# Preln GNN stack: node turns by DMA instead of TensorE, first norm on POOL, weight scale from a bound, new orders

## The chip, the cores and the metric

One Trainium2 chip, 8 cores. Every core runs the same program on 16 of the 128 graphs. The time is device microseconds (us) of the slowest core.

## The reference, cut to what matters

Each graph has 128 nodes of 128 features and a 128x128 adjacency. Four residual layers follow each other, each behind a layer norm and a relu. The second one (L1) is a gated graph network of five rounds with shared gate weights; most of the time goes there.

```python
h = jnp.maximum(_layernorm(x, axis=-1), 0.0)
x = x + _L0_gnn_ref(h, adj, ...)    # relu(concat(h, adj_norm @ h) @ weight + bias)
h = jnp.maximum(_layernorm(x, axis=-1), 0.0)
x = x + _L1_gnn_ref(h, adj, ...)
x = x + _L2_gnn_ref(relu_ln(x), adj, ...)   # softplus of a normalised Laplacian layer
x = x + _L3_gnn_ref(relu_ln(x), adj, ...)   # ((1 + eps) * h + adj @ h), then a two-layer MLP
# L1:
A = (adj != 0).astype(x.dtype)
for l in range(5):
    m = jnp.einsum('bnd,de->bne', h, weight[l])
    agg = jnp.einsum('bij,bid->bjd', A, m)
    h = _gru_cell(agg, h, w_ih, w_hh, b_ih, b_hh)   # r, z by sigmoid, n = tanh(i_n + r * h_n)
```

## The kernel before, in words

The 16 graphs of a core form four groups of four, and a tile of a group is 128x512. L1 is cut into 20 **steps**, one for each group and round; `STEP_GROUP` gives their order (0, 1, 0, 2, 1, 0, 3, 2, 1, 0, 3, 2, 1, 0, 3, 2, 1, 3, 2, 3). Each engine runs its own list of calls in program order, written out by hand at the end of its block; all order between engines is by semaphores. Nothing is scheduled at run time, so an instruction that waits holds back all that stands behind it on its engine.

Float32 values are split into two float16 parts (`_hi` and `_lo`) for TensorE (PE). PSUM has eight banks, named T Q R Z H X I J; `BANK_OF` says which one a use takes.

A step k of group g in round 1 or later, where `state` is kept with features on partitions:

1. `transposes(k)`, PE: four float32 transposes of `state` into bank T (`ps_T`, L762).
2. `node_high(k)`, ScalarE (ACT): `node_hi` from bank T (L652). `node_low(k)`, VectorE (DVE): `node_lo` is the rest (L429).
3. `aggregate(k)`, PE: eight matmuls `node_hi`/`node_lo` with the 0/1 `pattern` into bank Q (L849, L850).
4. `aggregate_high(k)`, ACT (L666), and `aggregate_low(k)`, DVE (L435), split the result.
5. `state_high(k)`, ACT (L662), and `state_low(k)`, POOL (L275), split `state`. PE's gates then make 18 matmuls of 128x512: `state_r/z/h` and `message_r/z/n`, three each (L826 to L828).
6. `gate_r`, `gate_z`, `gate_n` on ACT; `reset`, `candidate`, `take_new`, `update` on DVE (L441, L448, L454, L460); `keep` on POOL (L280). `update` writes the new `state`.

In round 0 `rows`, the output of the second norm, takes the place of the turned state.

Ahead of the loop stand, per group, the first norm (`statistics0` on DVE, `root0` on POOL, `normal0` on ACT, L608), L0 (`l0_turn`, `l0_products`, `l0_owns`, `l0_sum` on PE, `add_bias` on POOL, `gather` and `close0` on DVE) and the second norm. Once, the gate weights are made: five `fold` products, each copied to `wide` by ACT, their largest absolute value taken by DVE (`extreme_of_fold`, `extreme_of_hh`, `extreme_of_all`, `peak_of_row`), a power of two from it (`scales`), and the split into `w_hi` and `w_lo` (`split_high`, `split_low`). L2 and L3 run in five pieces behind the loop and partly within it. `warm` issues filler matmuls.

Of the kernel before, what the change touches and what calls it, by code (L numbers as in the profile page):

```python
# [12 lines left out]
P = 128  # L13
CORES = 8
GRAPHS = 128 // CORES
GB = 4
# [3 lines left out]
GATES = 3  # L20
# [26 lines left out]
BANK_OF = dict(l0_turn="X J X I".split(),  # L47
               l0_products="J I J X".split(),
               l0_owns="I J X I".split(),
               l0_sum="X I J X".split(),  # L50
               message_n="J I X J I X J I X J I X J I X I I J X T".split(),
               out_turn="J I I I".split(),
               lap_turn="J X J X".split(),
               l2_turn="J I Z J T".split(),
               l2_products="J J H Z H".split(),
               l2_sum="T R T I T".split(),
               mix="J H X J T".split(),
               hide0="R R H Z H".split(),
               hide1="Z J Z X R".split(),
               project="I R I J I".split())  # L60
# [46 lines left out]
def gnn_stack_kernel(nc, c):  # L107
    R_, Z_, N_ = range(GATES)
    with ExitStack() as ctx:
# [25 lines left out]
        wide = sb("wide", [P, LAYERS + 1, GATES * P])  # L135
# [3 lines left out]
        ext, top, wscale = sb("ext", [P, LAYERS + 2]), sb("top", [P, 4]), sb("wscale", [P, 1])  # L139
        peak = sb("peak", [1, 1])  # L140
# [8 lines left out]
        fold_bank = [psT, psQ, psR, psZ, psT]  # L149
        ps_row, ps_peak = psR[0:1, 0:P], psR[:, P:P + 1]  # L150
        bank_of = {use: [bank[n] for n in names] for use, names in BANK_OF.items()}

        class Norm:
# [11 lines left out]

        x_loaded, adj_loaded, adjT_loaded = (
# [5 lines left out]
        (folded, copied, fold_extremes, hh_extreme, extreme, row_made, peak_made, spread, scale_link, scales_ready,  # L172
         w_hi_done, w_lo_done) = sems(
            "folded copied fold_extremes hh_extreme extreme row_made peak_made spread scale_link scales_ready w_hi_done "
# [3 lines left out]
         l0_neigh_done, l0_own_done, l0_biased, l0_summed, l0_gathered, x1_done) = sems(  # L178
            "pattern_done row_summed row_safe row_inv_done l0_turned l0_rowsT_done l0_neigh_made l0_own_made "
            "l0_neigh_done l0_own_done l0_biased l0_summed l0_gathered x1_done")  # L180
# [23 lines left out]
        def _(sp):  # L204
# [8 lines left out]

            load_x(0)
# [5 lines left out]
            sp.dma_start(wide[:, LAYERS, :], c["hhT_in"]).then_inc(hh_loaded, 16)  # L220
# [9 lines left out]
            sp.dma_start(late_pack[:], c["late_in"]).then_inc(late_loaded, 16)  # L230
            for p, part in enumerate(PIECES):
                sp.wait_ge(out_done, p + 1)
                sp.dma_start(c["out"][:, bass.ds(part[0] * P, len(part) * P)], across(out, part)).then_inc(stored, 16)
# [3 lines left out]
        def _(pool):  # L237
# [6 lines left out]
            def root(n, parts, g):  # L244
                part = parts[g]
                if n is norm0 and g == 0:
                    pool.wait_ge(half_set, 1)
# [7 lines left out]
            def root0(g):  # L255
                root(norm0, GROUPS, g)
# [9 lines left out]

            def add_bias(g):
                pool.wait_ge(l0_own_done, g + 1)
                nc.gpsimd.tensor_tensor(graphs(across(own, GROUPS[g])), graphs(across(own, GROUPS[g])),
                                        l0_bias.to_broadcast([P, GB, P]), ALU.add).then_inc(l0_biased, 1)  # L270
# [764 lines left out]
```

## Time and profile before

| what | value |
|---|---|
| median of 3 runs | 185.27 us (184.46 to 185.34) |
| profiled execution, its own time | 185.58 us |
| its span on the slowest core | 183.0 us (cores 178.8 to 183.0) |
| busy: PE, DVE, ACT, POOL | 169.7, 155.0, 136.7, 95.9 us |
| granted TensorE clock | 0.991 to 1.000, the upper level (2.4 GHz) |

The 2.6 us between span and time lie outside the trace. PE's matmuls overlap in the records (a 512-column one is shown as 0.38 us long while the next starts 0.215 us later), so PE's busy time includes tails; its work is better read from starts.

### The profile page before, as it was taken

The numbers are of one execution on the slowest core, as the hardware profiler recorded it, in microseconds if no ns is written. First come the engines' busy times: TensorE is split into PE (matmuls) and PEld (weight loads), VectorE is DVE, ScalarE is ACT, GpSimd is POOL, SyncE is SP. The second block draws the span as 40 slices with busy tenths as digits, with TensorE's granted clock in tenths as the row PEclk, the third lists the DMA queues.
The fourth block names the chain that finished last, engine by engine and source line by source line (L and its number), as shares of the span: only waits on it lengthen the run. The fifth ranks groups of instructions, "written<-read, shape, count | busy, mean of one in ns | idle before, by whom it ended". The sixth has DMA issues, their size and how long they took to land.

```text
span 183.0 us, 3732 instructions; the slowest of 8 cores (178.8 to 183.0 us)
## 1 busy us (share of the span) xinstructions
PE 169.7 (93%) x1290; PEld 116.6 (64%) x1290; DVE 155.0 (85%) x450; ACT 136.7 (75%) x250; POOL 95.9 (52%) x103
## 2 busy tenths in 40 slices
PE   7939989998999999799999989999989999999993
PEld 7927788864445655355565546654458689887793
DVE  0348999999999999968987999999999999993942
ACT  2036789797988988496868967758769979898850
POOL 1104366339283575659984758735728273534610
PEclk9999999999999999999999999999999999999999
DMA  5999300000000000000000000000000000001021
GB/s 73 155 363 285 122 4 0 2 0 4 0 0 0 5 0 0 0 4 0 2 0 4 0 0 2 4 0 0 2 4 0 0 5 0 0 4 57 0 103 69
DMA packets 3185, 5.81 MB, mean 32 GB/s; under 512 B 480, under 2 KB 992, under 8 KB 3168
## 3 DMA queue, kind: packets, MB, share of 16 engines
q1 hardware_dynamic: 3168, 5.59, 10.9%
q8 instruction: 10, 0.16, 0.4%
q14 instruction: 7, 0.06, 0.1%
HBM read 4.54 MB, written 1.05 MB: 31 GB/s over the span
## 4 chain that ended last, share of the span: by engine, by line
DVE 38%; PE 36%; ACT 10%; issue 6%; DMA 6%; SPq 1%; DVEq 0%
DMA x<-x_in 6%; DVE norm_stats L320 4%; DVE rgate L441 3%; PE ps_T L762 3%; DVE node_lo L429 3%; PE ps_I L964 3%; DVE agg_lo L435 2%; DVE own L365 2%; PE ps_R L828 2%; PE ps_R L826 2%; PE ps_R L827 2%; DVE state L460 2%; PE ps_Z L826 2%; DVE norm_mv L326 2%; PE ps_Z L828 2%
## 5 line engine op out<-in xcount | busy, mean ns | idle before, releaser
L275 POOL TENSOR_TENSOR state_lo<-state,state_hi 128x512 f16<-128x512 f32 x20 | 23.7, 1186 | 32.8 <-ACT state_hi L662 21.6
L280 POOL TENSOR_TENSOR kept<-zgate,state 128x512 f32<-128x512 f32 x20 | 25.4, 1271 | 11.4 <-ACT zgate L677 11.3
L249 POOL TENSOR_TENSOR norm_rstd<-norm_var,minus_half 128x4 f32<-128x4 f32 (+1 forms) x18 | 17.0, 946 | 27.1 <-DVE norm_var L332 24.6
L608 ACT ACTIVATE rows<-x,norm_shift,norm_rstd 128x128 f32<-128x128 f32 x48 | 19.9, 485 | 10.3 <-POOL norm_shift L252 10.3
L320 DVE BATCH_NORM_STATS2 norm_stats<-x 128x6 f32<-128x128 f32 x64 | 14.0, 279 | 7.7 <-DMA x<-x_in 7.5
L671 ACT ACTIVATE rgate<-ps_R,brz,gscale 128x512 f32<-128x512 f32 x20 | 15.5, 777 | 6.6 <-PE ps_R L828 6.6
L677 ACT ACTIVATE zgate<-ps_Z,brz,gscale 128x512 f32<-128x512 f32 x20 | 15.6, 778 | 2.6 <-PE ps_Z L828 2.4
L666 ACT ACTIVATE agg_hi<-ps_Q 128x512 f16<-128x512 f32 x20 | 11.9, 597 | 6.0 <-PE ps_Q L850 5.9
L441 DVE SCALAR_TENSOR_TENSOR rgate<-ps_H,bhn,rgate 128x512 f32<-128x512 f32 x20 | 14.9, 745 | 1.6 <-ACT rgate L671 1.4
L435 DVE TENSOR_TENSOR agg_lo<-ps_Q,agg_hi 128x512 f16<-128x512 f32 x20 | 13.7, 685 | 1.0 <-ACT agg_hi L666 0.5
L773 PE MATMUL ps_H<-filler 128*128 128x128 f16 x196 | 13.2, 230 | 1.1 <-DVE filler L336 1.1
L773 PEld LDWEIGHTS ps_H<-filler 128*128 128x128 f16 x196 | 12.6, 104 | 1.1 <-DVE filler L336 1.1
L429 DVE TENSOR_TENSOR node_lo<-ps_T,node_hi 128x512 f16<-128x512 f32 x16 | 10.9, 684 | 2.2 <-ACT node_hi L652 2.2
L849 PE MATMUL ps_Q<-pattern,node_hi 128*128 128x128 f16 x80 | 11.1, 219 | 1.2 <-DVE agg_lo L435 1.0
L850 PE MATMUL ps_Q<-pattern,node_lo 128*128 128x128 f16 x80 | 11.1, 219 | 0.0
L762 PE MATMUL ps_T<-ident,state 128*128 128x128 f32 x64 | 9.8, 276 | 0.9 <-DVE state L460 0.8
L849 PEld LDWEIGHTS ps_Q<-pattern,node_hi 128*128 128x128 f16 x80 | 7.8, 98 | 4.2 <-DVE node_lo L429 2.7
L652 ACT ACTIVATE node_hi<-ps_T 128x512 f16<-128x512 f32 x16 | 9.6, 597 | 1.1 <-PE ps_T L762 0.8
L662 ACT ACTIVATE state_hi<-state 128x512 f16<-128x512 f32 x16 | 10.0, 630 | 0.3 <-DVE state L460 0.2
L762 PEld LDWEIGHTS ps_T<-ident,state 128*128 128x128 f32 x64 | 7.4, 141 | 3.6 <-DVE state L460 2.0
L850 PEld LDWEIGHTS ps_Q<-pattern,node_lo 128*128 128x128 f16 x80 | 7.8, 98 | 1.3
L826 PE MATMUL ps_H<-state_hi,w_hi 128*128 128x512 f16 x20 | 7.6, 379 | 1.0 <-DVE rgate L441 0.9
(273 smaller groups left out, 513.9 us busy)
## 6 DMA issues: line engine op xcount, KB each, us to landing
x<-x_in SPq DMA_DIRECT2D x4, 256.0 KB, 8.3
adjT<-adjT_in SPq DMA_DIRECT2D x4, 256.0 KB, 8.3
adj<-adj_in SPq DMA_DIRECT2D x4, 256.0 KB, 8.5
out<-hid SPq DMA_DIRECT2D x3, 256.0 KB, 2.6
fold_pack<-fold_in SPq DMA_DIRECT2D x1, 512.0 KB, 9.6
late_pack<-late_in SPq DMA_DIRECT2D x1, 448.0 KB, 9.6
out<-hid SPq DMA_DIRECT2D x2, 128.0 KB, 1.9
l_pack<-l_in SPq DMA_DIRECT2D x1, 192.0 KB, 8.5
```

Source lines behind the costliest of these rows:

```text
L249: nc.gpsimd.tensor_tensor(at(n.rstd, part), at(n.var, part), at(minus_half, part), ALU.pow)\
L275: nc.gpsimd.tensor_tensor(state_lo[g][:], state[g][:], state_hi[g][:], ALU.subtract).then_inc(state_ready, 1)
L280: nc.gpsimd.tensor_tensor(kept[g][:], zgate[g][:], state[g][:], ALU.mult).then_inc(kept_done, 1)
L320: last = nc.vector.bn_stats(n.stats[:, b, :], of(x, b))
L429: nc.vector.tensor_tensor(node_lo[g][:], across(rows, GROUPS[g]) if STEP_LAYER[k] == 0 else psT[:], node_hi[g][:], ALU.subtract).then_inc( ...
L435: nc.vector.tensor_tensor(agg_lo[g][:], psQ[:], agg_hi[g][:], ALU.subtract).then_inc(agg_split, 1)
L441: nc.vector.scalar_tensor_tensor(r[:], psH[:], bhn[:], r[:], ALU.add, ALU.mult).then_inc(reset_done, 1)
L608: last = nc.scalar.activation(of(rows, b), of(x, b), ACT.Relu, bias=n.shift[:, b:b + 1], scale=n.rstd[:, b:b + 1])
L762: last = nc.tensor.transpose(seat(ps, b), of(tile, b), ident[:])
L773: nc.tensor.matmul(psH[:, 0:P], filler[:], filler[:], start=True, stop=True)
L849: nc.tensor.matmul(psQ[:, here], node_hi[g][:, here], of(pattern, graph), start=True, stop=False)
L850: last = nc.tensor.matmul(psQ[:, here], node_lo[g][:, here], of(pattern, graph), start=False, stop=True)
```

## The change

Four edits, and new orders for all engines:

- **Turns by DMA.** From round 1 on, `transposes`, `node_high` and `node_low` are gone. Instead the SP queue issues, for each of 16 steps, one DMA transpose of `state_hi` to `node_hi` and one of `state_lo` to `node_lo` (128x512 float16 each, in four blocks). `aggregate` waits for both. In round 0 `node_low` moves from DVE to POOL.
- **First norm on POOL.** `normal0` is four POOL instructions per group in place of four on ACT; the relu moves into ACT's copy `l0_rowsT`.
- **Bounded weight scale.** The scale comes from the inputs (128 x largest `ihT` x largest `msgT`, or the largest `hhT`) and not from the folded products. DVE's five reductions over folds become two over the inputs; ACT's five copies to `wide` go; the splits read the fold from PSUM.
- **L0 bias on PE.** `add_bias` on POOL becomes four one-row matmuls per group in `l0_owns`.

```diff
+            def turn_high(k):
+                g = STEP_GROUP[k]
+                sp.wait_ge(state_hi_done, k + 1)
+                sp.dma_start_transpose(graphs(node_hi[g][:]), state_hi[g][:]).then_inc(hi_turned[g], 16)
+
+            def turn_low(k):
+                g = STEP_GROUP[k]
+                sp.wait_ge(state_ready, k + 1)
+                sp.dma_start_transpose(graphs(node_lo[g][:]), state_lo[g][:]).then_inc(lo_turned[g], 16)
...
             sp.dma_start(late_pack[:], c["late_in"]).then_inc(late_loaded, 16)
+            turn_high(2); turn_low(2); turn_high(4); turn_low(4); turn_high(5); turn_low(5); turn_high(7); turn_low(7)
...
+            def normal0(g):
+
+                pool.wait_ge(norm0.rstd_ready, g + 1)
+                for b in GROUPS[g]:
+                    last = nc.gpsimd.tensor_scalar(of(rows, b), of(x, b), norm0.mv[:, b, 0:1], norm0.rstd[:, b:b + 1],
+                                                   ALU.subtract, ALU.mult)
+                last.then_inc(norm0.rows_ready, 1)
...
+            def node_low(g):
+                pool.wait_ge(node_hi_done, g + 1)
+                nc.gpsimd.tensor_tensor(node_lo[g][:], across(rows, GROUPS[g]), node_hi[g][:], ALU.subtract).then_inc(node_ready, 1)
...
-            def extreme_of_fold(l):
-                dve.wait_ge(copied, l + 1)
-                nc.vector.tensor_reduce(ext[:, l:l + 1], wide[:, l, :], AX, ALU.max, apply_absolute_value=True)\
-                  .then_inc(fold_extremes, 1)
+            def extreme_of_fold():
+
+                dve.wait_ge(fold_loaded, 16)
+                nc.vector.tensor_reduce(ext[:, 0:1], ihT, AX, ALU.max, apply_absolute_value=True)
+                nc.vector.tensor_reduce(ext[:, 1:2], fold_pack[:, GATES * P:], AX, ALU.max, apply_absolute_value=True)\
+                  .then_inc(fold_extreme, 1)
...
+                for b in GROUPS[g]:
+                    nc.tensor.matmul(seat(ps, b), ones_row[:], l0_bias[0:1, 0], start=True, stop=False)
+                    last = nc.tensor.matmul(seat(ps, b), of(rowsT, b), l0_w[:, 0, :], start=False, stop=True)
...
+                    pe.wait_ge(hi_turned[g], 16 * STEP_LAYER[k])
+                    pe.wait_ge(lo_turned[g], 16 * STEP_LAYER[k])
...
-            warm(124); fold(0); l0_turn(0); fold(1); l0_products(0); l0_owns(0); fold(2); fold(3); l0_sum(0); fold(4)
+            warm("T", 144); l0_turn(0); warm("Q", 12); l0_products(0); l0_owns(0); l0_sum(0); warm("Z", 21)
```

The two program orders show how the loop is changed. First DVE in mid-loop, from `update(8)`, which writes `state1`, to `aggregate_low(12)`, the first use of the next round of that group. Before:

```order
L460 SCALAR_TENSOR_TENSOR state1<-ps_X,kept1 128x512
L429 TENSOR_TENSOR node_lo2<-ps_T,node_hi2 128x512
L454 SCALAR_TENSOR_TENSOR ps_J<-zgate0,ps_J 128x512
L460 SCALAR_TENSOR_TENSOR state0<-ps_J,kept0 128x512
L441 SCALAR_TENSOR_TENSOR rgate3<-ps_H,bhn,rgate3 128x512
L429 TENSOR_TENSOR node_lo1<-ps_T,node_hi1 128x512
L448 TENSOR_TENSOR ps_I<-ps_I,rgate3 128x512
L435 TENSOR_TENSOR agg_lo2<-ps_Q,agg_hi2 128x512
L423 SCALAR_TENSOR_TENSOR w_lo<-wide,wscale,w_hi 128x384
L441 SCALAR_TENSOR_TENSOR rgate2<-ps_H,bhn,rgate2 128x512
L435 TENSOR_TENSOR agg_lo1<-ps_Q,agg_hi1 128x512
```

Changed:

```order
L488 SCALAR_TENSOR_TENSOR state1<-ps_T,kept1 128x512
L476 TENSOR_TENSOR ps_J<-ps_J,rgate0 128x512
L516 TENSOR_TENSOR sums<-sums,has_sum 128x32
L518 TENSOR_SCALAR sums<-sums 128x16
L469 SCALAR_TENSOR_TENSOR rgate3<-ps_H,bhn,rgate3 128x512
L463 TENSOR_TENSOR agg_lo2<-ps_Q,agg_hi2 128x512
L476 TENSOR_TENSOR ps_X<-ps_X,rgate3 128x512
L482 SCALAR_TENSOR_TENSOR ps_J<-zgate0,ps_J 128x512
L488 SCALAR_TENSOR_TENSOR state0<-ps_J,kept0 128x512
L482 SCALAR_TENSOR_TENSOR ps_X<-zgate3,ps_X 128x512
L469 SCALAR_TENSOR_TENSOR rgate2<-ps_H,bhn,rgate2 128x512
L463 TENSOR_TENSOR agg_lo1<-ps_Q,agg_hi1 128x512
```

The three `node_lo` rows are gone from this stretch. Ten rows now stand between the state of group 1 and its next `agg_lo`, where nine stood.

Next SP's queue from its last load on. Before:

```order
L212 DMA adj<-adj_in 128x512
L206 DMA x<-x_in 128x512
L209 DMA adjT<-adjT_in 128x512
L212 DMA adj<-adj_in 128x512
L230 DMA late_pack<-late_in 128x896
L233 DMA out<-hid 128x512 x3
L233 DMA out<-hid 128x256 x2
```

Changed, the first turns (32 in all stand ahead of the stores):

```order
L245 DMA late_pack<-late_in 128x896
L222 DMA_TRANSPOSE node_hi0<-state_hi0 128x4x128
L227 DMA_TRANSPOSE node_lo0<-state_lo0 128x4x128
L222 DMA_TRANSPOSE node_hi1<-state_hi1 128x4x128
L227 DMA_TRANSPOSE node_lo1<-state_lo1 128x4x128
```

SP sat idle in the loop; now two transposes of each step wait in it, in order.

Last DVE at the start, behind the statistics of group 1's first norm (`norm0_var`). Before:

```order
L332 TENSOR_SCALAR norm0_var<-norm0_mv 128x4
L387 TENSOR_REDUCE ext<-wide 128x1
L382 TENSOR_REDUCE ext<-wide 128x1
L353 TENSOR_REDUCE sums<-adj 128x4
L356 TENSOR_SCALAR row_inv<-sums 128x4
L358 RECIPROCAL row_inv<-row_inv 128x4
L320 BN_STATS norm0_stats<-x 128x6 x4
L326 BN_AGGR norm0_mv<-norm0_stats 128x2 x4
L331 TENSOR_SCALAR norm0_minus_mean<-norm0_mv 128x4
L332 TENSOR_SCALAR norm0_var<-norm0_mv 128x4
L365 SCALAR_TENSOR_TENSOR own<-ps_X,row_inv,own 128x128 x4
L382 TENSOR_REDUCE ext<-wide 128x1
```

Changed:

```order
L376 TENSOR_SCALAR norm0_var<-norm0_mv 128x4
L416 TENSOR_REDUCE ext<-fold_pack 128x1
L417 TENSOR_REDUCE ext<-fold_pack 128x1
L422 TENSOR_REDUCE ext<-hhT 128x1
L398 SCALAR_TENSOR_TENSOR own<-ps_I,row_inv,own 128x128 x4
L427 TENSOR_REDUCE peak<-ps_R 1x3
L429 SCALAR_TENSOR_TENSOR bound<-peak 1x1
L432 TENSOR_TENSOR bound<-bound,peak 1x1
L404 SCALAR_TENSOR_TENSOR x<-own,x 128x512
```

Group 0's `gather` (its row of `own`) is now behind three reductions; the row sums of group 1 and the statistics of group 2, which stood ahead of it, come later.

## Rows read from the trace of the kernel before

**Rows 1.** The chain that ended last, by engine.

```profile
DVE 38%; PE 36%; ACT 10%; issue 6%; DMA 6%; SPq 1%; DVEq 0%
```

**Rows 2.** Busy time by stretch (count), then clock, DMA share, GB/s.

```profile
14.40:42.80 28.40, 26.98 (x237) 21.92 (x237) 27.58 (x111) 23.41 (x51) 13.85 (x17) 1.00 0.19 62
42.80:76.20 33.40, 30.53 (x192) 16.29 (x193) 32.29 (x63) 27.77 (x49) 21.09 (x19) 1.00 0.00 1
76.20:116.10 39.90, 39.38 (x245) 21.80 (x243) 35.32 (x59) 31.10 (x50) 28.82 (x24) 1.00 0.01 2
116.10:151.20 35.10, 33.58 (x257) 22.41 (x255) 34.13 (x112) 27.90 (x47) 18.71 (x19) 1.00 0.01 1
151.20:183.00 31.80, 28.78 (x237) 24.85 (x234) 21.83 (x92) 22.82 (x50) 11.53 (x18) 1.00 0.09 33
```

**Rows 3.** Timeline of DVE: updates of steps 6, 14 and 19.

```profile
79.08 0.68 DVE L460 SCALAR_TENSOR_TENSOR state<-ps_J,kept 128x512 f32<-128x512 f32 x1
...
116.11 0.69 DVE L460 SCALAR_TENSOR_TENSOR state<-ps_X,kept 128x512 f32<-128x512 f32 x1
...
150.52 0.69 DVE L460 SCALAR_TENSOR_TENSOR state<-ps_T,kept 128x512 f32<-128x512 f32 x1
```

**Rows 4.** Groups of instructions: count, busy us, mean ns, idle before.

```profile
L429 DVE TENSOR_TENSOR node_lo<-ps_T,node_hi 128x512 f16<-128x512 f32 x16 | 10.9, 684 | 2.2 <-ACT node_hi L652 2.2
L429 DVE TENSOR_TENSOR node_lo<-rows,node_hi 128x512 f16<-128x512 f32 x4 | 2.7, 680 | 0.1
L382 DVE TENSOR_REDUCE ext<-wide 128x1 f32<-128x384 f32 x5 | 2.6, 544 | 0.0
L435 DVE TENSOR_TENSOR agg_lo<-ps_Q,agg_hi 128x512 f16<-128x512 f32 x20 | 13.7, 685 | 1.0 <-ACT agg_hi L666 0.5
L662 ACT ACTIVATE state_hi<-state 128x512 f16<-128x512 f32 x16 | 10.0, 630 | 0.3 <-DVE state L460 0.2
L666 ACT ACTIVATE agg_hi<-ps_Q 128x512 f16<-128x512 f32 x20 | 11.9, 597 | 6.0 <-PE ps_Q L850 5.9
L275 POOL TENSOR_TENSOR state_lo<-state,state_hi 128x512 f16<-128x512 f32 x20 | 23.7, 1186 | 32.8 <-ACT state_hi L662 21.6 <-ACT state_hi L659 11.2
L280 POOL TENSOR_TENSOR kept<-zgate,state 128x512 f32<-128x512 f32 x20 | 25.4, 1271 | 11.4 <-ACT zgate L677 11.3
```

**Rows 5.** Timeline of PE: a gate's last matmul, a turn, the next gate.

```profile
67.41 0.38 PE L828 MATMUL ps_Z<-agg_hi,w_lo 128*128 128x512 f16 x1
...
67.62 0.60 PE L762 MATMUL ps_T<-ident,state 128*128 128x128 f32 x4
...
68.06 0.38 PE L826 MATMUL ps_H<-state_hi,w_hi 128*128 128x512 f16 x1
...
68.28 0.38 PE L827 MATMUL ps_H<-state_lo,w_hi 128*128 128x512 f16 x1
```

**Rows 6.** DMA issues: KB each, median us from issue to landing.

```profile
adj<-adj_in SPq DMA_DIRECT2D x4, 256.0 KB, 8.5
out<-hid SPq DMA_DIRECT2D x3, 256.0 KB, 2.6
...
out<-hid SPq DMA_DIRECT2D x2, 128.0 KB, 1.9
```

**Rows 7.** Timeline of the start, to the first gate matmul (merged instructions share a row).

```profile
9.58 1.65 ACT L608 ACTIVATE rows<-x,norm_shift,norm_rstd 128x128 f32<-128x128 f32 x4 [7.56 <-POOL norm_shift L252]
...
14.43 0.87 DVE L320 BATCH_NORM_STATS2 norm_stats<-x 128x6 f32<-128x128 f32 x4 [2.14 <-DMA x<-x_in]
...
15.31 1.06 PE L767 MATMUL ps_I<-l_pack,rowsT 128*128 128x128 f32 x8
...
24.12 0.16 DVE L332 TENSOR_SCALAR norm_var<-norm_mv 128x4 f32<-128x4 f32 x1
...
33.42 1.12 ACT L631 ACTIVATE w_hi<-wide,wscale 128x384 f16<-128x384 f32 x2 [0.97 <-DVE bhn L414]
...
35.24 0.38 PE L826 MATMUL ps_R<-state_hi,w_hi 128*128 128x512 f16 x1
```

More of the change, by code:

```diff
@@ L571, in _ @@
-            nonzero(1); split_low(0); nonzero(2); split_low(1); nonzero(3); sum_rows(3); gather(2); node_low(1); close0(2)
-            reset(0); candidate(0); statistics1(2); take_new(0); update(0); split_low(2); aggregate_low(1); node_low(2)
-            split_low(3); gather(3); reset(1); close0(3); aggregate_low(2); node_low(3); statistics1(3); candidate(1)
-            aggregate_low(3); reset(2); take_new(1); candidate(2); update(1); column_sums(2); take_new(2); node_low(4)
-            update(2); reset(3); aggregate_low(4); candidate(3); node_low(5); late_weights(); node_low(6); aggregate_low(5)
@@ L586, in _ @@
-            take_new(15); clip(0); update(15); keep_lapT(0); reset(16); aggregate_low(17); node_low(18); candidate(16)
-            statistics_of_rows(0); reset(17); take_new(16); candidate(17); update(16); aggregate_low(18); take_new(17)
-            leave(1); update(17); keep_lapT(1); statistics2(1); node_low(19); reset(18); clip(1); candidate(18)
-            statistics_of_rows(1); take_new(18); aggregate_low(19); update(18); add_relu(0); keep_lapT(2); leave(2)
-            statistics2(2); clip(2); statistics_of_rows(2); reset(19); candidate(19); close2(0); take_new(19); update(19)
@@ L591, in _ @@
[L591 to L594 removed]
+            constants(); statistics0(0); column_sums(0); sum_rows(0); nonzero(0); statistics0(1); extreme_of_fold()
@@ new lines, in _ @@
+            update(8); candidate(9); factors(); reset(10); aggregate_low(11); candidate(10); take_new(9); update(9)
+            take_new(10); reset(11); aggregate_low(12); update(10); late_weights(); candidate(11); reset(12)
+            aggregate_low(13); take_new(11); update(11); keep_lapT(0); candidate(12); reset(13); take_new(12)
+            aggregate_low(14); candidate(13); update(12); take_new(13); reset(14); update(13); candidate(14)
+            aggregate_low(15); take_new(14); update(14); reset(15); candidate(15); aggregate_low(16); leave(0); take_new(15)
@@ new lines, in _ @@
+            statistics2(0); update(15); clip(0); reset(16); aggregate_low(17); candidate(16); statistics_of_rows(0)
+            take_new(16); reset(17); keep_lapT(1); candidate(17); update(16); aggregate_low(18); take_new(17); leave(1)
+            update(17); statistics2(1); reset(18); clip(1); candidate(18); statistics_of_rows(1); take_new(18); update(18)
+            aggregate_low(19); leave(2); statistics2(2); reset(19); candidate(19); clip(2); take_new(19)
+            statistics_of_rows(2); update(19); add_relu(0); close2(0); leave(3); statistics3(0); statistics2(3)
@@ L613, in first_table @@
                 functions(GATE_TABLE)
-            def normal0(g):
-                norm(norm0, GROUPS, g)
             def normal1(g):
@@ L793, in spread_peak @@
                 pe.wait_ge(peak_made, 1)
-                nc.tensor.matmul(ps_peak, ones_row[:], peak[:], start=True, stop=True).then_inc(spread, 1)
+                nc.tensor.matmul(ps_peak, ones_row[:], bound[:], start=True, stop=True).then_inc(spread, 1)
             def l0_turn(g):
```

331 lines of the change are left out of this document (161 added, 170 removed).

## The prediction, made before the changed kernel was run

> **What bounds the kernel now.** I read the chain first: DVE and PE hold 38% and 36% of it, so two engines take turns as the bound [rows 1]. The busy time by stretch says where [rows 2]. I cut it at the updates of steps 0, 5 and 14 and at the end of step 19. The reader is to see that DVE is busy for 97% of the first two stretches (27.58 of 28.40 and 32.29 of 33.40 us) and of the fourth (34.13 of 35.10), while in the third PE is (39.38 of 39.90) and DVE has 4.6 us free. Behind step 19 no engine is full, PE's 28.78 us contain fillers, and the last pieces' chain sets the pace. ACT and POOL are nowhere the bound. The clock is at its upper level throughout (1.00), so no gain or loss is due from it now. The updates themselves are my milestones: step 6 at 79.08, step 14 at 116.11, step 19 at 150.52 us [rows 3]; step 0's, at 42.8, ends the first stretch.
>
> **The sum, by stretch.** For stretches in which DVE is full I compare the two program orders up to the same update and price what differs.
>
> To update(6), DVE: nine `node_low` (steps 0 to 8) are gone, 9 x 0.68 = 6.1 us [rows 4]. Five fold reductions at 0.54 become two over 384 and 640 columns, at that row's rate 0.54 + 0.91; saved 2.7 - 1.45 = 1.2. `late_weights`, `aggregate_low(8)` and `reset(7)` now stand behind this update: about 0.7 each from the `agg_lo` row's length, 2.1. Lost negations of the mean and the two added operations on the peak cancel. Together -9.4 us.
>
> From update(6) to update(14), PE: eight steps took 37.0 us, 4.63 each. A turn takes PE 0.44 us, from its first start at 67.62 to the next gate at 68.06 [rows 5]. Eight fewer give -3.5; `lap_turn(0)`, four transposes too, moves in, +0.4. Together -3.1. DVE would permit more, but it is not full there.
>
> From update(14) to update(19), DVE: cumulated over the orders, 20 `node_low` are gone by the end and 17 by update(14), so 3 x 0.68 = 2.0. `add_relu(0)`, `close2(0)` and `keep_lapT(2)` go behind update(19), 3 x 0.65; `leave(0)` comes in (four operations, about 1.1) and `keep_lapT(0)` goes out (0.6). Together -3.5. What lands behind step 19 is 1.9 us of DVE work where DVE has 10 us free; I cost it at nothing, at +1.9 if the last group's chain meets it.
>
> Sum -16.0 us.
>
> **What comes back.** First, the start. PE's first gate matmul stands at 35.24, just behind the weight split at 33.42 [rows 7]. In the changed order DVE, from the landing of group 1's x at 14.43, does 1.5 us of statistics, 1.9 of reductions, a gather, the peak, `close0` and the second norm's statistics, and ends at 21.5 where it ended at 24.28. Behind it come POOL's root, ACT's norm (1.65), `node_hi`, two splits and two copies, `state_low`: the first gate at about 29. But from there to the last gate of step 6 PE's order holds 38.2 us: 7 x 18 gate matmuls at 0.215, the distance of starts [rows 5], 27.1; six aggregates, 2.7; three turns of `rows` and of group 3's first norm, about 2.1; two folds, 0.9; and six L0 products of groups 2 and 3 at 0.9 (eight rows in 1.06 with the tail [rows 7]), 5.4. These L0 products lie inside now. 29 + 38.2 + 2.5 for the last gate, tanh and update is 69.7. DVE's queue allows 79.1 - 9.4 = 69.7 too. Two full engines that wait for each other do not both stay full: +2.5, my choice; ends 0 and 4.
>
> Second, the turns. No row shows a DMA transpose. The path from an update to the next aggregate was turn, `node_hi` (as long as an `agg_hi`), `node_lo`: 0.6 + 0.6 + 0.7 = 1.9. Now it is `state_hi` 0.63, `state_lo` 1.19 [rows 4] and a landing. The nearest landings are the stores at the quiet end, 2.6 us for 256 KB and 1.9 for 128 KB, the size of one half; the far end is a load's 8.5, which queued behind other loads [rows 6]. I take 2.6, since the second half is issued over a us after the first. The order leaves room: between update(p) and `aggregate_low(k)` of the same group stand 4.9 to 9.8 us of DVE work, mean 6.9 over 16 turns. Take off `state_hi`, `state_lo`, the aggregate (0.45), `agg_hi` (0.60) and some 0.4 of hand-offs, 3.3 in all: 1.6 to 6.5 us are left for the landing. At 2.6 only steps 5, 8 and 13 overrun (rooms 1.7, 2.1, 1.6): 0.9 + 0.5 + 1.0 = +2.4. At 1.9 the cost is under 1. While such an `aggregate` waits, all later gates wait behind it on PE, and through them ACT.
>
> VectorE: DVE Perf Modes in the Trainium skill, section The three transpose paths, gives 1309 ns for a 128x128 bf16 block by the DMA crossbar against 390 ns on TensorE, which speaks against this edit; the trace has TensorE's four in 0.60 us. By it four blocks would be an estimated 5.2 us a half, and this cost about +6 instead of +2.4. Advanced Engine Details and Errata (the Trainium skill, X-Bar Transpose) says instead that transposing DMAs are as fast as plain ones; no run here shows either.
>
> Hidden edits. ACT loses `node_high` (16 x 0.60), five copies and four norms, and was not full. POOL gains `normal0` and `node_low` and loses `add_bias`. No row has a POOL scalar operation of 128x128; between a quarter of a `kept` (0.32) and ACT's 0.41 (1.65 for four), four cost 1.3 to 1.65, so the norm takes as long as on ACT. If a piece took 0.8 the start would slip by some 1.5 us per group. PE's 16 bias matmuls cost at most 16 x 0.11 = 1.8 us, half of it in PE's 38.2 at most.
>
> So -16.0 + 2.5 + 2.4 = -11.1: the span goes from 183.0 to 171.9, and with the 2.6 outside it the time to 174.5. The profiled run (185.58) lies 0.3 above the median of 185.27, so **174.2 us**.
>
> **Rivals.**
>
> - *More hidden than I allow* (0.12): landings near 1.9 and both queues full. -16 + 1.5 gives 168.5 + 2.6 - 0.3, about 171; with the DVE bound in the third stretch too, 168.
> - *Late landings* (0.20): a turn takes about 5 us, half-way between the row ends of 1.9 and 8.5. Each round of a group then overruns its mean room of 3.6 by 1.4, and a group has four turned rounds: 5.6 in place of 2.4, and half as much again where the loss is not shared. 178 to 180. For it: the far row of 8.5. Against it: those loads were queued, these are not.
> - *The gain is eaten* (0.05): rooms overrun by 4 us a round, or the order collides; 185. Needs a landing of 7.6.
> - *SP's queue becomes the bound* (0.08), on the other side. All 32 turns go through one in-order queue. If a turn must end before the next starts and takes T, a step needs 2T. From the first turn near 39 us to the last, 16 x 2T; then 8 us for step 19 and 31.8 for the rest. At T = 4.0 (two of the 1.9 landings and handling) that is 39 + 128 + 8 + 31.8 = 206.8, 209 us. It decides from T = 3.25 on, where it gives 39 + 104 + 8 + 31.8 = 182.8, no gain. For it: nothing in rows but that issues of plain loads never overlapped with waits. Against it: the stores' 1.9. The page's 1309 ns a block, taken as occupancy, is this rival with T at an estimated 5.2.
> - *The forecast* (0.55): 170 to 178 around 174.2.
>
> **Chances and range.** Anything within 0.5% (about what a measurement of this kernel tells from no change) is "same". Faster are the first, second and last cases, 0.87, less a little for late landings that grow: 0.86. Same 0.04, from the eaten gain. Slower 0.10. The range leaves out half of the best case, the eaten gain and the queue: 168 to 181.
>
> **What would show it.** Right: no float32 turns of state on PE in rounds 1 to 4; a landing of 2 to 3 us; first gate near 29 us; update(6) near 72 us, update(14) near 107 (steps at 4.2 to 4.4 us), update(19) near 139; the rest 31 to 33 us. Wrong: `ps_Q`'s matmuls wait for the DMA at many steps, SP's issues last over 3 us, the first norm on POOL over 2 us per group, or the granted clock falls because PE has more gaps.

## The result: 1.5% slower, and the profile after

The changed kernel took 189.97 us in the median (187.26 to 191.83, 10 runs), the kernel before 185.49 beside it. The ratio is 1.0155, 95% interval [1.0113, 1.0197]: slower, outside the range. The forecast of 174.2 us was 15.8 us short. Runs in a disturbed state are left out of all ratios and of the differences in us between kernels, so there the changed kernel counts as 1.0155 x 185.5 = 188.4 us.

The spans by core, two of eight:

```profile
core 3: 181.3 us, clock 1.000
core 6: 188.1 us, clock 0.973
```

Core 3 ran at the upper level throughout and took what it took before (181.1). It is the quickest of the eight: cores 0, 1 and 5, with a clock of 0.999 or more, took 183.2 to 183.5. Four cores had the clock lowered, and the slowest sets the time. Below I read the steps on core 3 and the clock on core 7.

Core 6's chain by engine, for [rows 1]:

```profile
PE 78%; DVE 9%; issue 4%; DMA 3%; POOL 3%; ACT 3%; POOLq 0%; DVEq 0%
```

The two engines that took turns have become one. Busy time by stretch on core 3, cut at the same updates, for [rows 2] (us and count for PE, PEld, DVE, ACT, POOL; then clock, DMA share, GB/s):

```profile
14.40:40.58 26.18, 25.92 (x201) 19.30 (x201) 20.48 (x81) 14.08 (x27) 18.28 (x22) 1.00 0.23 68
40.58:78.30 37.72, 37.70 (x231) 21.40 (x229) 29.77 (x69) 29.28 (x52) 25.32 (x24) 1.00 0.18 36
78.30:114.40 36.10, 35.36 (x214) 17.93 (x213) 28.18 (x47) 25.77 (x40) 26.25 (x22) 1.00 0.29 59
114.40:147.20 32.80, 29.50 (x223) 18.92 (x221) 30.89 (x108) 23.30 (x38) 18.06 (x18) 1.00 0.14 25
147.20:181.20 34.00, 31.06 (x249) 26.52 (x249) 24.28 (x95) 23.07 (x52) 13.10 (x21) 1.00 0.09 32
```

DVE was relieved as meant, and has 8 us free in the second stretch; PE has 0.02. The first gate and the updates of steps 6, 14 and 19 on core 3, for [rows 3, 7]:

```profile
32.18 0.38 PE L850 MATMUL ps_R<-state_hi,w_hi 128*128 128x512 f16 x1
...
78.30 0.69 DVE L488 SCALAR_TENSOR_TENSOR state<-ps_J,kept 128x512 f32<-128x512 f32 x1
...
114.40 0.69 DVE L488 SCALAR_TENSOR_TENSOR state<-ps_X,kept 128x512 f32<-128x512 f32 x1
...
146.54 0.68 DVE L488 SCALAR_TENSOR_TENSOR state<-ps_J,kept 128x512 f32<-128x512 f32 x1
```

The update of step 0 stands up to 4 us apart on different cores, before and after, so I compare distances (before on core 6, whose rows are above):

| stretch | before | foretold | after, core 3 |
|---|---|---|---|
| start to first gate | 35.2 (core 3: 33.5) | 29 | 32.2 |
| first gate to update(6) | 43.8 | 43 | 46.1 |
| update(6) to update(14) | 37.0 | 35 | 36.1 |
| update(14) to update(19) | 34.4 | 32 | 32.1 |
| update(19) to the end | 32.5 | 31 to 33 | 34.8 |

Over the eight cores the first gate came at 31.2 to 35.3 us before and at 32.1 to 35.5 after, so the start gained little.

The groups that moved to POOL, for `node_lo` in [rows 4] and ACT's norm in [rows 7], and the landings, for [rows 6]:

```profile
L285 POOL TENSOR_SCALAR rows<-x,norm_mv,norm_rstd 128x128 f32<-128x128 f32 x16 | 12.9, 821 | 0.4
L334 POOL TENSOR_TENSOR node_lo<-rows,node_hi 128x512 f16<-128x512 f32 x4 | 5.1, 1265 | 5.7 <-ACT node_hi L668 5.7
...
node_hi<-state_hi SPq DMA_TRANSPOSE x16, 2.4
node_lo<-state_lo SPq DMA_TRANSPOSE x16, 2.5
```

A turned half lands after 2.4 to 2.5 us; the prediction took 2.6. The norm on POOL costs 0.82 us a graph, twice the 0.41 on ACT. What I had not priced rightly is `l0_owns`, on core 3's PE (start, length; the distance of starts is the price):

```profile
13.34 0.48 PE L837 MATMUL ps_H<-l_pack,ones_row 1*128 1x128 f32 x2
13.76 0.49 PE L838 MATMUL ps_H<-l_pack,rowsT 128*128 128x128 f32 x2
14.18 0.48 PE L837 MATMUL ps_H<-l_pack,ones_row 1*128 1x128 f32 x2
14.59 0.49 PE L838 MATMUL ps_H<-l_pack,rowsT 128*128 128x128 f32 x2
...
16.58 1.06 PE L780 MATMUL ps_I<-neigh,adjT 128*128 128x128 f32 x8
```

A bias product takes 0.41 us, and the product of all rows beside it, 0.22 where four stand in a row [rows 7], takes 0.41 too. A group's own products grew from 0.9 to 3.24 us. On core 7 the clock falls in the same place, first PE's timeline, then two stretches of it:

```profile
40.23 0.48 PE L837 MATMUL ps_X<-l_pack,ones_row 1*128 1x128 f32 x2
40.64 0.79 PE L838 MATMUL ps_X<-l_pack,rowsT 128*128 128x128 f32 x2
41.23 1.91 PE L780 MATMUL ps_H<-neigh,adjT 128*128 128x128 f32 x8
```

```profile
38.00:40.00 2.00, 2.00 (x11) 1.40 (x11) 1.97 (x5) 2.00 (x6) 0.94 (x1) 1.00 0.00 0
...
42.00:44.00 2.00, 2.00 (x11) 1.67 (x9) 0.00 (x0) 0.00 (x0) 0.00 (x0) 0.50 0.00 0
```

PE was busy throughout both stretches, yet the granted clock went from 1.00 to 0.50, from 2.4 to 1.2 GHz, and the four products behind the last pair (x8 in the records) took 1.91 us in place of 1.06.

### The profile page after: what moved, and what is told of

Same layout as the page of the kernel before. It is cut to its first block, busy times and chain, and to the rows that moved or that the text cites. A ratio compares the mean times of both kernels' runs of the same rounds, so it can differ in the third digit from the quotient of the medians.

```text
span 188.1 us, 3688 instructions; the slowest of 8 cores (181.3 to 188.1 us)
## 1 busy us (share of the span) xinstructions
PE 177.6 (94%) x1284; PEld 121.4 (65%) x1284; DVE 141.6 (75%) x424; ACT 118.3 (63%) x211; POOL 107.3 (57%) x115
## 4 chain that ended last, share of the span: by engine, by line
PE 78%; DVE 9%; issue 4%; DMA 3%; POOL 3%; ACT 3%; POOLq 0%; DVEq 0%
PE ps_R L850 4%; PE ps_Z L850 4%; PE ps_R L851 4%; PE ps_R L852 4%; PE ps_Z L851 4%; PE ps_Z L852 4%; DMA x<-x_in 3%; PE ps_Q L870 3%; PE ps_T L775 2%; PE ps_Q L871 2%; PE ps_H L850 2%; PE ps_H L852 2%; PE ps_H L851 2%; PE ps_J L780 2%; PE ps_H L780 2%
## 5 line engine op out<-in xcount | busy, mean ns | idle before, releaser
L301 POOL TENSOR_TENSOR state_lo<-state,state_hi 128x512 f16<-128x512 f32 x20 | 23.1, 1159 | 19.4 <-ACT state_hi L678 16.0
L267 POOL TENSOR_TENSOR norm_rstd<-norm_var,minus_half 128x4 f32<-128x4 f32 (+1 forms) x14 | 13.0, 925 | 23.3 <-DVE norm_var L363 17.1
L633 ACT ACTIVATE rows<-x,norm_shift,norm_rstd 128x128 f32<-128x128 f32 x32 | 13.2, 486 | 1.3 <-POOL norm_shift L270 1.3
L789 PE MATMUL ps_T<-filler 128*128 128x128 f16 x180 | 13.0, 245 | 1.0 <-DVE filler L367 1.0
L789 PEld LDWEIGHTS ps_T<-filler 128*128 128x128 f16 x180 | 12.6, 112 | 1.1 <-DVE filler L367 1.0
L285 POOL TENSOR_SCALAR rows<-x,norm_mv,norm_rstd 128x128 f32<-128x128 f32 x16 | 12.9, 821 | 0.4
L278 POOL TENSOR_TENSOR norm_rstd<-norm_var,minus_half 128x4 f32<-128x4 f32 x4 | 4.4, 1102 | 9.7 <-DVE norm_var L376 9.7
L334 POOL TENSOR_TENSOR node_lo<-rows,node_hi 128x512 f16<-128x512 f32 x4 | 5.1, 1265 | 5.7 <-ACT node_hi L668 5.7
L850 PE MATMUL ps_R<-agg_hi,w_hi 128*128 128x512 f16 x21 | 8.0, 380 | 0.3 <-DVE agg_lo L463 0.3
L656 ACT ACTIVATE rowsT<-ps_T 128x512 f32<-128x512 f32 x2 | 1.2, 593 | 11.2 <-PE ps_T L775 11.2
```

The costliest lines, as they stand in the source:

```text
L301: nc.gpsimd.tensor_tensor(state_lo[g][:], state[g][:], state_hi[g][:], ALU.subtract).then_inc(state_ready, 1)
L789: nc.tensor.matmul(ps[:, 0:P], filler[:], filler[:], start=True, stop=True)
L850: nc.tensor.matmul(ps[:], w_hi[:, layer, w_at], hi, start=start, stop=False)
```

## The experiments

The kernel before ran beside each experiment, with a median of 185.3 to 185.6 us. "Base" is the kernel of the first experiment.

**1. The bias as a product of all rows.** `l0_bias` stands in all 128 partitions, so the identity gives the same sum.

```diff
-nc.tensor.matmul(seat(ps, b), ones_row[:], l0_bias[0:1, 0], start=True, stop=False)
+nc.tensor.matmul(seat(ps, b), ident[:], l0_bias[:, 0], start=True, stop=False)
```

> The changed kernel with one edit: the bias matmul takes the 128-row identity as stationary and the replicated bias as moving operand in place of one row of ones. Theory A (the one-row stationary, alternating with a 128-row one, keeps PE from overlapping weight loads and lowers its activity): a group's L0 own products fall from 3.3 us to about 1.8, the granted clock stays at 1.00 on all cores, time 187.5 to 181 or less (ratio to before about 0.97 to 0.98). Theory B (POOL's first norm delays the start, PE's L0 products don't matter): products as slow or time within 1 us of the changed kernel's 188. Theory C (the DMA turns cost it): no change either.

Measured: 181.54 us, ratio 0.977 [0.969, 0.986]: 7 us off the changed kernel, and faster than before. The clock is at least 0.997 on every core of the profiled execution. PE, core 0:

```profile
15.50 0.39 PE L837 MATMUL ps_H<-l_pack,ident 128*128 128x128 f32 x2
15.73 0.39 PE L838 MATMUL ps_H<-l_pack,rowsT 128*128 128x128 f32 x2
15.95 0.39 PE L837 MATMUL ps_H<-l_pack,ident 128*128 128x128 f32 x2
```

Each product takes 0.22. 32 products x 0.19 are 6.1 us of the 7; the clock, at its upper level again, would be the rest.

**2. The first norm back on ACT**, in the changed kernel.

```diff
-root0(0); normal0(0); root0(1); normal0(1)   # POOL
+root0(0); root0(1)                           # POOL; ACT: normal0(0) ahead of l0_rowsT(0)
```

> The changed kernel with the first norm back on ACT (root and shift on POOL, four ACT operations a group). Theory B: the first turn of rows in L0 comes 1.5 us earlier, later groups up to 5 us earlier, time 3 us or more below the changed kernel's (ratio about 1.00 or less). Theory A: PE has the same work from its first gate matmul on and is full, so update(6) and the time move by under 1.5 us (ratio about 1.01).

Measured: 188.67 us, 1.014 [1.006, 1.022]; not told apart from the changed kernel. The slow norm on POOL is not the cause.

**3 and 4. The one-row and the 128-row bias in the kernel before**, whose orders and turns stay.

```diff
-per_graph(ps, rowsT, lambda b: l0_w[:, 0, :], GROUPS[g]).then_inc(l0_own_made, 1)
+for b in GROUPS[g]:
+    nc.tensor.matmul(seat(ps, b), ones_row[:], l0_bias[0:1, 0], start=True, stop=False)
+    last = nc.tensor.matmul(seat(ps, b), of(rowsT, b), l0_w[:, 0, :], start=False, stop=True)
```

> The kernel before with only the L0 bias moved from POOL to PE by one-row matmuls, its orders otherwise the same. Theory A: own products of a group take 3.3 in place of 1.0 us, PE gets 9 us more work, part of it in place of 64 fillers; time up by 3 to 7 us (ratio 1.015 to 1.04), perhaps with a lower clock on some cores. Theory B or C: within 1 us of before, since POOL's four adds are saved.

> The kernel before with the bias alone moved to PE, as a 128-row product (with one-row products it took 198.7 us, with the clock at 0.84 to 0.95 between 10 and 77 us on the core looked at). Theory (the one-row products cost PE 0.4 us a pair and bring the clock down): clock 1.00, pairs of 0.22 us, and the time is 184 to 189, 1.8 us of PE at most per group more in the start and no adds on POOL. Rival (any bias product in the old order costs this much, since the sums of layer 0 come late): 194 or more.

Measured: 198.69 us, 1.069 [1.061, 1.077], with one row; 187.57, 1.009 [1.006, 1.013], with 128. The form of the product is worth 11 us here. The one-row kernel is 13 us above the kernel before, where I had expected 3 to 7. Its core 3:

```profile
20.00:30.00 10.00, 9.98 (x63) 7.85 (x63) 7.40 (x34) 5.99 (x15) 2.51 (x5) 0.84 0.03 10
```

Its PE is busy for 9.98 of 10 us and gets a clock of 0.84; the kernel before has 1.00 there.

**5. What a small product costs by itself.** Base with the norm on ACT and eight one-row products in a row in the place of 22 fillers; and, apart from it, the changed kernel with the bias product over 64 rows.

```diff
-warm("X", 22); spread_peak()
+rows_alone("X", 8); spread_peak()
...
-nc.tensor.matmul(seat(ps, b), ones_row[:], l0_bias[0:1, 0], start=True, stop=False)
+nc.tensor.matmul(seat(ps, b), pick[:], l0_bias[0:64, 0], start=True, stop=False)
```

> The changed kernel with the bias as a 128-row product and the first norm on ACT, and 22 fillers ahead of the spread of the peak replaced by 8 one-row products of 128 columns in a row, with no other product between them. Norm: with the norm on POOL this kernel took 181.5 us; if the norm's engine matters no more than it did in the changed kernel (188.7 against 190.0), it takes 180 to 182; if the slower first norm (0.82 us a graph on POOL) holds the start now that PE doesn't, 178 to 180. One-row products: if their price is their own, each takes about 0.3 us here too; if it is the switching between one-row and 128-row products, eight in a row take about 0.11 us each.

> The changed kernel with the bias product over 64 rows (a 64x128 stationary tile whose first row is ones) in the place of one row. If what costs is that PE changes between tiles of fewer and of all 128 rows, each product still takes 0.41 us and the time is 187 to 190, as with one row. If it is the single row, the products take 0.22 and the time is 181 to 182.

Measured: 181.57 us, 0.980 [0.977, 0.984] (the norm's engine is again worth nothing that can be measured, though the eight products, 1.9 us, stand for 1.2 us of fillers), and 186.71 us, 1.006 [1.002, 1.009]. The eight in a row, then the 64-row pair:

```profile
17.84 2.05 PE L787 MATMUL ps_X<-l_pack,ones_row 1*128 1x128 f32 x16
19.73 0.28 PE L808 MATMUL ps_R<-bound,ones_row 1*128 1x1 f32 x2
```

```profile
13.07 0.48 PE L841 MATMUL ps_H<-l_pack,pick 64*128 64x128 f32 x2
13.49 0.49 PE L842 MATMUL ps_H<-l_pack,rowsT 128*128 128x128 f32 x2
13.91 0.49 PE L841 MATMUL ps_H<-l_pack,pick 64*128 64x128 f32 x2
```

One-row products among themselves take 1.89 / 8 = 0.24 us (x16 in the records, two for each product): neither of the prices that I had expected, but about that of 128-row ones. 64 rows beside 128 cost 0.42 each. So the price is the change between tiles of fewer and of all rows, about 0.19 us each way. TensorEngine Tiling (Array Packing) in the Trainium skill, section Key Properties, says that changing the tiling mode drains TensorE; the trace fits, at 0.19 us a change, though it shows the price and not what PE does in it. The 64-row kernel is 5 us over base and 2 us under the one-row kernel. In its profiled execution the clock stayed at 0.999 or above. Over all executions (eight cores each) the mean clock of a core was 0.985 or less in 24 of 96 cases with one row, in 7 of 80 with 64 rows (four of them in one execution at 0.82 to 0.84, the other three at 0.97) and in none of 32 in base. So the clock falls far more often with the single row, but not with it alone. Why it falls no run shows.

**6. No bias at all.** Base with the bias left out of the computation. And an f16 form of it: two f16 products of all ones times a tile whose first row holds the bias's high or low half.

```diff
-nc.tensor.matmul(seat(ps, b), ident[:], l0_bias[:, 0], start=True, stop=False)
-last = nc.tensor.matmul(seat(ps, b), of(rowsT, b), l0_w[:, 0, :], start=False, stop=True)
+last = nc.tensor.matmul(seat(ps, b), of(rowsT, b), l0_w[:, 0, :], start=True, stop=True)
```

> The changed kernel with layer 0's bias left out of the computation altogether: no bias product, nothing on POOL. It bounds what the bias costs. Theory (PE is the bound from the start on): against the 128-row form (181.5) PE has 16 x 0.22 - 16 x 0.11 = 1.8 us less in all, 0.45 a group: 180 us at least 179.5; against the changed kernel with its one-row products 9.2 us less of PE: that kernel's 190.0 minus 180 is then what the bias on PE cost. Rival (the start's other chain, DVE's fold reductions or POOL, holds the first gate): 181.5, no change.

> The changed kernel with the bias added on PE by two f16 products of 128 rows (all ones times a tile whose first row holds the bias's high, then its low half). If f16 products of 128 rows cost 0.055 us here as the fillers do, a group's own products take 0.9 + 8 x 0.055 = 1.33 us, against 1.8 in the fp32 form and 0.9 without bias, and the time lies between those two kernels (181.5 and 179.0): 180. Rival (changing the type within an accumulation costs like changing the rows did): products of 0.4 us again and 185 or more.

Measured: 178.98 us, 0.964 [0.960, 0.967], and 182.27, 0.983 [0.976, 0.990]. My expectation for the first had the old 0.11 in it; a product is 0.22, so 3.5 us of PE went, and 2.5 came through. The f16 pair costs 0.11, the product behind it 0.28, and the kernel is not told apart from base. It is no clean test of the pair: DVE also makes the two halves there, and on three cores PE waits 0.5 to 1.8 us ahead of the first pair.

**7. Bias on POOL, norm on ACT**, as both were before, in the new orders with the DMA turns: a `tensor_tensor` add behind `root0(1)`, `root0(2)`, `state_low(1)` and `state_low(2)`.

```diff
-root0(1); normal0(1); root1(0); root0(2)
+root0(1); add_bias(0); root1(0); root0(2); add_bias(1)
```

> The changed kernel with the bias added by POOL and the first norm applied by ACT, as both were before; turns by DMA and the new orders stay. Theory (the bias matmuls of one row are what the gain was lost to): nothing of it is left on PE, own products take 1.0 us per group again, the clock stays at 1.00 on every core, and with some 1.8 us less of PE per group than the kernel with the bias as a full product (181.5 us) the time is 177 to 182 us; above 180 if POOL, whose adds now stand ahead of its other work, brings the sums of layer 0 late. Rival (the new orders or the turns cost by themselves): 185 us or more.

Measured: 185.37 us, 1.001 [0.998, 1.003]: 4 us more than base, where I had expected 177 to 182. POOL, then DVE's `gather`, core 4:

```profile
41.76 1.28 POOL L289 TENSOR_TENSOR own<-own,l_pack 128x512 f32<-128x512 f32 x1
43.00 1.16 POOL L295 TENSOR_TENSOR state_lo<-state,state_hi 128x512 f16<-128x512 f32 x1
44.11 1.27 POOL L289 TENSOR_TENSOR own<-own,l_pack 128x512 f32<-128x512 f32 x1
48.08 1.02 POOL L267 TENSOR_TENSOR norm_rstd<-norm_var,minus_half 128x4 f32<-128x4 f32 x1 [2.70 <-DVE norm_var L357]
```

```profile
43.08 1.13 DVE L390 SCALAR_TENSOR_TENSOR own<-ps_H,row_inv,own 128x128 f32<-128x128 f32 x4 [1.89 <-POOL own L289]
```

The first add stands behind `node_low(1)` and `state_low(1)` in POOL's queue, DVE waits 1.89 us for it, and the root that hangs on DVE's work moves from 44.66 (base) to 48.08; update(1) comes at 53.7 for 50.4. POOL itself is idle for 2.70 us ahead of that root. So what costs is the place that I gave the adds in the queue, not POOL's load, and this doesn't say that PE is the better place in any order.

**8. The DMA turns alone**, in the orders of before, with `state_high` where `node_high` stood.

```diff
-state_high(k) ... transposes(k) ... node_high(k) ... node_low(k)
+state_high(k)   # in node_high's place; SP: turn_high(k); turn_low(k)
```

> The kernel before with only the turns by DMA from round 1 on, its orders otherwise the same (state_high stands where node_high stood on ACT). Theory A or B: turns save 16 x 0.44 us of PE and 16 x 0.68 us of DVE, though the orders were not made for them; faster by 2 to 8 us (ratio 0.96 to 0.99), aggregates wait for the DMA at few steps. Theory C: the landing of 2.5 us behind state_lo and SP's issue of 1.2 us each stall the aggregates; not faster (ratio 1.00 or more).

Measured: 212.63 us, 1.141 [1.130, 1.152]. The waits of PE's weight loads, core 3 (us, times, longest):

```profile
PEld ps_Q L856 <- issue: 29.7, 14, 5.3
```

The turn lands in the same 2.4 us, but the old orders leave no room for it: PE waits at 14 aggregates, and the clock is lower too (0.935 to 0.959 on the cores). So the turns by DMA need the new orders. What they are worth in them isn't measured: no run has the new orders with the float32 turns, and the bounded weight scale was not run by itself either.

**9. Is it DVE or PE that a step costs?** Base with 16 spare subtractions on DVE, with 16 x 8 fillers on PE, and with both.

```diff
+nc.vector.tensor_tensor(spare_out[:], spare[:], spare[:], ALU.subtract)   # behind update(k), k = 2, 4..18
...
+for _ in range(8 if STEP_LAYER[k] else 0):                                # ahead of aggregate(k)
+    nc.tensor.matmul(psQ[:, 0:P], filler[:], filler[:], start=True, stop=True)
```

> The kernel with the bias as a 128-row product (181.5 us), with one more 128x512 subtraction on DVE, of a spare tile, behind the update of steps 2 and 4 to 18: 16 x 0.69 = 11.0 us of DVE work that nobody waits for, about as much as the changed kernel took away from it. Theory (the prediction credited DVE's relief in full, but PE is full from the first gate to the end of step 19 and DVE has 3 to 9 us free in each stretch): less than half comes through, 183 to 187. Rival (DVE still sets the loop, as the prediction had it to update(6) and from update(14)): 190 or more.

> The kernel with the bias as a 128-row product (181.5 us), with eight fillers (8 x 0.055 = 0.44 us, the price of a float32 turn) ahead of the aggregate of the 16 steps of rounds 1 to 4: 7.0 us of PE work. Theory (PE sets the loop): 6 to 7.5 us come through, 187.5 to 189, and every step in rounds 1 to 4 grows by 0.44 us. Rival (PE and DVE share the path evenly, or the waits for the turned halves hide it): 183 to 186.

> The kernel with the bias as a 128-row product (181.5 us), with both additions: 11.0 us of spare subtractions on DVE and 7.0 us of fillers on PE. If the two add up as the prediction's sum had it, 181.5 + 7.0 + 5.5 = 194.0. If the engines hide each other's work (the longer of two queues sets a step), 190 to 192, and then the relief of each engine is worth less once the other is relieved; if they wait for each other in turns, 195 or more.

Measured: 188.52 us, 1.013 [1.011, 1.016]; 187.07, 1.008 [1.005, 1.011]; 190.25, 1.023 [1.016, 1.031]. Over base: 6.8 of 11.0 us, 5.5 of 7.0, and 8.5 of 18.0. Both single prices are high, DVE's higher than my theory allowed, PE's just under it, but they don't add: 12.3 would be their sum. The third expectation held, that the two engines hide each other's work.

**10. The stretch behind update(19).** Three edits of base, each by itself: `l2_sum(1)` ahead of `out_turn(3)` in another bank, with the 48 fillers there spread anew as 49; `lap_turn(3)` and `mix(0)` in the place of 20 fillers, and 19 more left out; `l2_sum(0)` ahead of `aggregate(19)` and its relu ahead of update(19).

```diff
-l2_products(1); warm("Q", 34); out_turn(3); l2_sum(1)
+l2_products(1); warm("Q", 15); l2_sum(1); out_turn(3)
-l2_turn(2); warm("R", 14); l2_products(2)
+l2_turn(2); warm("Q", 34); l2_products(2)
...
-warm("J", 20); l2_sum(2); mix(0); lap_turn(3); l2_turn(3); warm("Q", 19); hide0(0)
+lap_turn(3); mix(0); l2_sum(2); l2_turn(3); hide0(0)
...
-state_r(19); aggregate(19)
+state_r(19); l2_sum(0); aggregate(19)
```

> The kernel with the bias as a 128-row product, and the second piece's layer-2 sum in a bank of its own (R for T) and ahead of the last group's out_turn instead of behind it. Theory: the tail of the changed kernel is 34 us against 32.3 before since these 8 matmuls (1.8 us) stand behind the last update with PE busy from there to the end; ahead of it they fall into PE's idle 3 us, and the time falls by 1 to 2 us, to 179.5 to 180.5, last update to end 32 to 33. Rival: the tail is set by DVE's or ACT's chain, and moving them leaves 181.5.

> The kernel with the bias as a 128-row product (181.5 us), with the turn of the last group's adjacency and the first piece's mix ahead of the third piece's layer-2 sum in the place of 20 fillers, and 19 fillers ahead of the first hidden layer left out. Theory (the tail is 34.8 us against 32.3 before since PE's chain there now holds 2.2 us of fillers and the second piece's sum, where before it held 0.4 us of fillers): 1.5 to 2.2 us less, 179.3 to 180, last update to end 32.5 to 33.3. Rival (fillers only fill a wait for ACT or DVE, or keep the clock up): 181 to 182, or more with a clock under 1.00 at the end.

> The kernel with the bias as a 128-row product (181.5 us), with the first piece's layer-2 sum ahead of the last aggregate, where PE waits 1.4 us for the turned halves, and its relu ahead of the last update on DVE. If the stretch behind the last update (34.8 us against 32.3) is set by the first piece's chain, it falls by 1 to 2 us, and the time to 180 to 180.5. If it is set by PE's own work there, or by the later pieces, the time stays within 0.5 of 181.5.

Measured: 184.6 us, 0.993 [0.989, 0.996]; 187.83, 1.010 [1.006, 1.015]; 184.5, 0.994 [0.990, 0.998]. All three are slower than base, so my theory fell each time. PE with the second edit, and its stretch after the second wait, core 3:

```profile
150.79 1.94 PE L780 MATMUL ps_I<-self_adjT,rows 128*128 128x128 f32 x8 [2.23 <-ACT rows L633]
...
157.95 2.04 PE L970 MATMUL ps_I<-rowsT,late_pack 128*128 128x512 f32 x2 [2.37 <-ACT rowsT L733]
```

```profile
158.00:160.00 2.00, 2.00 (x3) 0.97 (x4) 1.90 (x12) 1.79 (x5) 0.20 (x1) 0.50 0.00 0
```

Without its fillers PE only waits for ACT, and behind each wait of over 2 us the clock stands at 0.50. With the third edit the wait ahead of `out_turn(3)` grew to 2.78 us. On its core 4, which kept the clock, the last update comes at 144.48 and the span is 179.2: 34.7 from there, as in base, so the first piece's sum doesn't set this stretch. What is late is ACT's third norm: first before, core 3, then base, core 4.

```profile
153.15 1.64 ACT L608 ACTIVATE rows<-x,norm_shift,norm_rstd 128x128 f32<-128x128 f32 x4
```

```profile
150.94 1.64 ACT L633 ACTIVATE rows<-x,norm_shift,norm_rstd 128x128 f32<-128x128 f32 x4
```

The updates stand at 148.77 and 144.04: 4.4 us from update to norm became 6.9, as much more as the stretch grew. Two things lie between. DVE's two operations `add_relu(0)` and `close2(0)` now stand behind update(19), and the norm's inputs are ready 5.4 us behind it in place of 3.5. And ACT takes the norm up 1.5 us after that, in place of 0.9, straight behind `l2_neigh(2)`, which stood behind the norm before. In the third edit the inputs were ready after 4.9 us, and the norm still started 6.9 behind the update. So it is ACT's queue, or what feeds it, that ends last. That this is the cause of the longer stretch is argued, not shown: ACT's order was not tried.

## Why the prediction was wrong, point by point

- **The step that failed: "PE's 16 bias matmuls cost at most 16 x 0.11 = 1.8 us".** The 0.11 was a transposition's, from [rows 5]; a product of this size is 0.22 by [rows 7]. And one row between 128-row products costs 0.41 and makes its neighbour cost 0.41: 9.6 us of PE in place of 1.8, and the clock on four cores. I listed it under hidden edits, on the engine that my own count had full from the first gate on. Experiment 1 gives 7 us back; experiment 6 puts the rest of the bias at 2.5. Even so this step is not the whole miss: 4.8 us are left without any bias.
- **The start: first gate at 29.** It came at 32.2. Two groups' own products lie ahead of it, 4.7 us of PE more. Without any bias product it comes at 29.6 to 31.0 over the cores. The norm on POOL, which I named as the risk, was 0.82 a graph and did nothing (experiments 2 and 5).
- **PE's 38.2 us from the first gate to step 6.** The count itself held. On base's core 6 its two 128-row bias groups add 1.8 us and one wait of 0.86: 40.9 where 41 were measured. With one-row products two groups add 4.7 instead.
- **The sum of -16.0.** To update(6) I took -9.4 from DVE and then found PE's bound equal to it, and let +2.5 stand for the meeting of the two. Without any bias product that part came as foretold, yet the kernel is at 179.0, still 4.8 us above the forecast. Its slowest core (4, span 176.7) says where they lie: 30.5 us to the first gate for 29, 43.0 to update(6) for 43, 37.0 to update(14) for 35, 31.4 to update(19) for 32, and 34.7 behind it for 31 to 33. So the second term failed too, -3.1 us of PE from the 37.0 of that stretch. On core 7 PE is busy throughout it, and no aggregate waits:

```profile
74.78:109.85 35.07, 35.07 (x214) 17.91 (x212) 28.18 (x47) 25.70 (x40) 26.25 (x22) 1.00 0.33 59
```

  PE's own work is thus 35.1 us and not 33.9. The other seven cores take 36.6 to 37.5, about what the kernel before took (37.0). There PE stands idle 1.2 to 2.2 us ahead of two aggregates, where only the turned halves are left to wait for, and single halves land after up to 4.9 us; core 4:

```profile
77.77 0.22 PE L869 MATMUL ps_Q<-pattern,node_hi 128*128 128x128 f16 x1 [0.95 <-issue]
...
97.28 0.22 PE L869 MATMUL ps_Q<-pattern,node_hi 128*128 128x128 f16 x1 [0.73 <-issue]
```

  Experiment 9 adds that reliefs of the two engines must not be summed: 8.5 us together for 12.3 one by one.
- **update(14) to update(19):** 32.1 for 32 foretold, 31.7 to 33.2 over the cores. DVE's term was right to a us here. From update(6) to update(14) the changed kernel took 36.1 for 35 (35.7 to 37.3 over the cores).
- **The turns.** The landing was foretold at 2.6 and is 2.4 to 2.5. VectorE: DVE Perf Modes in the Trainium skill, section The three transpose paths, has 1309 ns a block, an estimated 5.2 us a half; the trace disagrees, at 2.4 to 2.5 a half. Advanced Engine Details and Errata (the Trainium skill), X-Bar Transpose, has transposing DMAs as fast as plain ones; the trace comes near but does not agree, as a half is 128 KB and a plain store of 128 KB lands in 1.9 to 2.0. SP's issues take 1.2 us in the median, so the queue rival (T of 3.25 or more) fell too. But single landings reach 5.0. Base, core 4: SP's issue, then PE's wait for it.

```profile
67.14 1.19 SPq L227 DMA_TRANSPOSE node_lo<-state_lo  x1
...
72.27 0.22 PE L870 MATMUL ps_Q<-pattern,node_hi 128*128 128x128 f16 x1 [1.83 <-issue]
```

  It costs 1.8 us here; four of base's eight cores show an update(6) that is late by about as much. What delays it no run shows.
- **The last stretch, costed at nothing with +1.9 "if the last group's chain meets it".** It grew by 2.3 to 2.5. The alternative was nearer, though it is most likely ACT's queue that does it: in experiment 10 the norm's inputs came 0.5 us sooner and it started no sooner.
- **The rivals.** Being slower had a chance of 0.10, nearly all of it by SP's queue (0.08). It came by a mechanism that had none: a price on PE. That PE's gaps might lower the clock was said; that it falls with PE full was not.

## What to carry to other kernels

Price a matmul by the row that matches its operation, shape and neighbours: a few products of fewer rows strewn among 128-row ones can cost twice, for themselves and for the next. When an edit moves work onto the engine that the new order fills, that work is on the path however small it looks. Reliefs of two engines that pass work to each other must not be summed, and fillers are not free time: take them out only where PE gets real work at once. The best kernel measured that computes everything is base, 181.5 us, 2.3% under the kernel before.

## What the runs showed that I had not expected

- A change between a 1-row or 64-row and a 128-row stationary tile costs 0.19 us; one row against 128 rows costs no more in itself (0.24 against 0.22).
- The granted clock fell to 0.50 with PE busy throughout, in and just behind stretches of one-row products, and behind idle stretches of 2.0 to 2.8 us, though one core kept it behind 2.78. With `l2_sum(1)` ahead of `out_turn(3)`, core 3, the row behind the wait and the stretch that follows:

```profile
147.59 0.49 PE L955 MATMUL ps_R<-late_pack,rowsT 128*128 128x128 f32 x2 [2.05 <-ACT neigh L718]
```

```profile
148.00:150.00 2.00, 2.00 (x12) 2.00 (x11) 1.05 (x2) 1.43 (x4) 0.46 (x2) 0.51 0.01 4
```

- A transposing DMA of a 128x512 f16 half (128 KB) lands in 2.4 to 2.5 us, beside the 1.9 to 2.0 us of a plain 128 KB store, but now and then in up to 5.
